# A convolution's weight forms: one of them made by TensorE, the rest by VectorE alone

## The edit

VectorE makes the sum of the end taps and both parts' differences; GpSimd keeps only the streams, and starts the first one at once. TensorE makes the form of point 2 as three float32 products of the raw taps with the identity times 1, 2 and 4, which GpSimd fills, into one of three PSUM banks; two blocks are made before the first product, and that of block w + 2 behind the products of block w. VectorE's low part of this form reads PSUM. ScalarE takes two forms in one instruction where it took them singly. The factors -1/2, -1/6 and 1/6 of the forms move to the output sums.

```diff
@@ -290,14 +290,15 @@
 
         w_bufs = [at.cut(f"w_raw{i}", [128, TAPS, 2 * D]) for i, at in enumerate((*raw_at, h_raw))]
         w_raw = [w_bufs[i] for i in RAW_OF]
-        w_sum = y_raw.cut("w_sum", [128, 3, 2 * D])
+        w_sum = y_raw.cut("w_sum", [128, 2, 2 * D])
         w_ends = g_raw.cut("w_ends", [128, 2 * D])
-        w_minus, w_plus, w_two = w_sum[:, 0], w_sum[:, 1], w_sum[:, 2]
+        w_plus, w_minus = w_sum[:, 0], w_sum[:, 1]
+        eyes = y_raw.cut("eyes", [128, TAPS, 128])
 
         consts_in, norm_in, ones_set = sem("c_consts_in"), sem("norm_in"), sem("c_ones_set")
         w_in = [sem(f"w_in{i}") for i in range(3)]
-        w_ends_ready, w_signs, w_twos, w_hi, w_lo, w_lo_ends = (
-            sem(x) for x in ("w_ends_ready", "w_signs", "w_twos", "w_hi", "w_lo", "w_lo_ends"))
+        w_ends_ready, w_signs, w_twos, w_hi, w_lo, eyes_set = (
+            sem(x) for x in ("w_ends_ready", "w_signs", "w_twos", "w_hi", "w_lo", "eyes_set"))
         zeros_set, x_in = sem("zeros_set"), [sem(f"x_in{i}") for i in range(2)]
         diff_ready, stream_ready, mix_ready, s_hi, s_lo = (
             sem(x) for x in ("diff_ready", "stream_ready", "mix_ready", "s_hi", "s_lo"))
@@ -314,6 +315,14 @@
         SUMS = 8
         FREED = 1, 3, 4, 7, 8
 
+        def ends(tile):
+
+            return tile[:, 0::TAPS - 1]
+
+        def two_bank(w):
+
+            return bank[NF + w % (8 - NF)]
+
         def conv_bank(s, i):
 
             return bank[(NF * s + i) % 8]
@@ -327,7 +336,6 @@
                 prior = [v for v in range(w) if RAW_OF[v] == i]
                 if prior:
                     sp.wait_ge(w_lo, 3 * (prior[-1] + 1))
-                    sp.wait_ge(w_lo_ends, 2 * (prior[-1] + 1))
                 for k, name in enumerate(("W1T", "W2T")):
                     sp.dma_start(w_raw[w][:, :, k * D:(k + 1) * D], a[name][:, w]).then_inc(w_in[i], 16)
 
@@ -386,14 +394,11 @@
                 act.wait_ge(w_in[RAW_OF[w]], 32 * (RAW_OF[:w].count(RAW_OF[w]) + 1))
                 if w == NW - 1:
                     act.wait_ge(w_lo, 3 * w)
-                    act.wait_ge(w_lo_ends, 2 * w)
-                for f, src in ((0, raw[:, 0]), (4, raw[:, 2])):
-                    act.activation(conv_w[0][:, w, f], src, ACT.Copy).then_inc(w_hi, 1)
+                act.activation(conv_w[0][:, w, 0::NF - 1], ends(raw), ACT.Copy).then_inc(w_hi, 1)
                 act.wait_ge(w_signs, 2 * w + 2)
-                act.activation(conv_w[0][:, w, 1], w_plus, ACT.Copy, scale=G_SCALE[1]).then_inc(w_hi, 1)
-                act.activation(conv_w[0][:, w, 2], w_minus, ACT.Copy, scale=G_SCALE[2]).then_inc(w_hi, 1)
-                act.wait_ge(w_twos, 2 * w + 2)
-                act.activation(conv_w[0][:, w, 3], w_two, ACT.Copy, scale=G_SCALE[3]).then_inc(w_hi, 1)
+                act.activation(conv_w[0][:, w, 1:3], w_sum, ACT.Copy).then_inc(w_hi, 1)
+                act.wait_ge(w_twos, w + 1)
+                act.activation(conv_w[0][:, w, 3], two_bank(w)[:], ACT.Copy).then_inc(w_hi, 1)
                 if w in FIRST:
                     high(FIRST.index(w))
             act.wait_ge(consts_in, 3 * 16)
@@ -416,7 +421,12 @@
         def _(pool):
             pool.memset(neg_half[:], -0.5).then_inc(ones_set, 1)
             pool.memset(eps[:], LN_EPS).then_inc(ones_set, 1)
-            pool.wait_ge(ones_set, 2)
+            for k in range(TAPS):
+                pool.memset(eyes[:, k], 0.0).then_inc(ones_set, 1)
+            pool.wait_ge(ones_set, 2 + TAPS)
+            for k in range(TAPS):
+                pool.affine_select(out=eyes[:, k], in_=eyes[:, k], compare_op=ALU.not_equal, fill=float(2 ** k), base=0,
+                                   pattern=[[-1, 128]], channel_multiplier=1).then_inc(eyes_set, 1)
 
             def streams(k):
 
@@ -430,17 +440,8 @@
                 pool.wait_ge(diff_ready, k + 1)
                 pool.tensor_tensor(stream[:, :, 1], stream[:, :, 3], stream[:, :, 1], ALU.subtract).then_inc(stream_ready, 1)
 
-            for w in range(NW):
-                raw = w_raw[w]
-                pool.wait_ge(w_in[RAW_OF[w]], 32 * (RAW_OF[:w].count(RAW_OF[w]) + 1))
-                wait(pool, w_signs, 2 * w)
-                pool.tensor_tensor(w_ends, raw[:, 0], raw[:, 2], ALU.add).then_inc(w_ends_ready, 1)
-                for i, (f, tap) in enumerate(((0, 0), (4, 2))):
-                    pool.wait_ge(w_hi, NF * w + i + 1)
-                    pool.tensor_tensor(conv_w[1][:, w, f], raw[:, tap], conv_w[0][:, w, f].bitcast(F32), ALU.subtract
-                                       ).then_inc(w_lo_ends, 1)
-                if w in FIRST:
-                    streams(FIRST.index(w))
+            for k in range(2):
+                streams(k)
 
             def inv_std(i, n, out):
                 pool.wait_ge(mv_ready[i], T * n + T)
@@ -480,17 +481,22 @@
             for w in range(NW):
                 raw = w_raw[w]
                 dve.wait_ge(w_in[RAW_OF[w]], 32 * (RAW_OF[:w].count(RAW_OF[w]) + 1))
+                wait(dve, w_signs, 2 * w)
+                dve.tensor_tensor(w_ends, raw[:, 0], raw[:, 2], ALU.add).then_inc(w_ends_ready, 1)
+                dve.wait_ge(w_ends_ready, w + 1)
                 wait(dve, w_lo, 3 * w)
-                dve.scalar_tensor_tensor(w_two, raw[:, 1], 2.0, raw[:, 0], ALU.mult, ALU.add).then_inc(w_twos, 1)
-                dve.wait_ge(w_ends_ready, w + 1)
                 dve.tensor_tensor(w_plus, w_ends, raw[:, 1], ALU.add).then_inc(w_signs, 1)
                 dve.tensor_tensor(w_minus, w_ends, raw[:, 1], ALU.subtract).then_inc(w_signs, 1)
-                dve.wait_ge(w_twos, 2 * w + 1)
-                dve.scalar_tensor_tensor(w_two, raw[:, 2], 4.0, w_two, ALU.mult, ALU.add).then_inc(w_twos, 1)
-                for i, (f, src) in enumerate(((1, w_plus), (2, w_minus), (3, w_two))):
-                    dve.wait_ge(w_hi, NF * w + i + 3)
-                    dve.scalar_tensor_tensor(conv_w[1][:, w, f], src, G_SCALE[f], conv_w[0][:, w, f].bitcast(F32),
-                                             ALU.mult, ALU.subtract).then_inc(w_lo, 1)
+                dve.wait_ge(w_hi, 3 * w + 1)
+                dve.tensor_tensor(conv_w[1][:, w, 0::NF - 1], ends(raw), conv_w[0][:, w, 0::NF - 1].bitcast(F32), ALU.subtract
+                                  ).then_inc(w_lo, 1)
+                dve.wait_ge(w_signs, 2 * w + 2)
+                dve.wait_ge(w_hi, 3 * w + 2)
+                dve.tensor_tensor(conv_w[1][:, w, 1:3], w_sum, conv_w[0][:, w, 1:3].bitcast(F32), ALU.subtract
+                                  ).then_inc(w_lo, 1)
+                dve.wait_ge(w_hi, 3 * w + 3)
+                dve.tensor_tensor(conv_w[1][:, w, 3], two_bank(w)[:], conv_w[0][:, w, 3].bitcast(F32), ALU.subtract
+                                  ).then_inc(w_lo, 1)
                 if w in FIRST:
                     mix(FIRST.index(w))
                     low(FIRST.index(w))
@@ -506,12 +512,12 @@
                 k = SUMS * n
                 dve.wait_ge(comp_done, NF * n + 1)
                 wait(dve, h_ready, n)
-                dve.tensor_tensor(y[:, 1], m1, bias12[0:TOK], ALU.add).then_inc(out_sum, 1)
+                dve.scalar_tensor_tensor(y[:, 1], m1, G_SCALE[1], bias12[0:TOK], ALU.mult, ALU.add).then_inc(out_sum, 1)
                 dve.wait_ge(comp_done, NF * n + 2)
                 dve.wait_ge(out_sum, k + 1)
-                dve.tensor_tensor(y[:, 2], m2, y[:, 1], ALU.add).then_inc(out_sum, 1)
+                dve.scalar_tensor_tensor(y[:, 2], m2, G_SCALE[2], y[:, 1], ALU.mult, ALU.add).then_inc(out_sum, 1)
                 dve.wait_ge(out_sum, k + 2)
-                dve.tensor_tensor(y[:, 1], y[:, 1], m2, ALU.subtract).then_inc(out_sum, 1)
+                dve.scalar_tensor_tensor(y[:, 1], m2, -G_SCALE[2], y[:, 1], ALU.mult, ALU.add).then_inc(out_sum, 1)
                 dve.wait_ge(comp_done, NF * n + 3)
                 dve.tensor_tensor(y[:, 0], m0, y[:, 2], ALU.add).then_inc(out_sum, 1)
 
@@ -520,9 +526,9 @@
                 k = SUMS * n
                 dve.wait_ge(comp_done, NF * n + 4)
                 dve.wait_ge(out_sum, k + 4)
-                dve.tensor_tensor(y[:, 0], m3, y[:, 0], ALU.add).then_inc(out_sum, 1)
-                dve.scalar_tensor_tensor(y[:, 1], m3, 2.0, y[:, 1], ALU.mult, ALU.add).then_inc(out_sum, 1)
-                dve.scalar_tensor_tensor(y[:, 2], m3, 4.0, y[:, 2], ALU.mult, ALU.add).then_inc(out_sum, 1)
+                dve.scalar_tensor_tensor(y[:, 0], m3, G_SCALE[3], y[:, 0], ALU.mult, ALU.add).then_inc(out_sum, 1)
+                dve.scalar_tensor_tensor(y[:, 1], m3, 2.0 * G_SCALE[3], y[:, 1], ALU.mult, ALU.add).then_inc(out_sum, 1)
+                dve.scalar_tensor_tensor(y[:, 2], m3, 4.0 * G_SCALE[3], y[:, 2], ALU.mult, ALU.add).then_inc(out_sum, 1)
                 dve.wait_ge(comp_done, NF * n + 5)
                 dve.wait_ge(out_sum, k + 7)
                 dve.tensor_tensor(y[:, 2], m4, y[:, 2], ALU.add).then_inc(out_sum, 1)
@@ -588,6 +594,17 @@
```

(13 more changed lines are left out.)

## The computation

```
def _conv1d(x, W, b):
    y = lax.conv_general_dilated(x, W, window_strides=(2,), padding=((PAD, PAD),), dimension_numbers=('NCH', 'OIH', 'NCH'))
    return y + b[None, :, None]
x = jnp.transpose(h, (0, 2, 1))                    # (32, 256, 750)
y1 = jnp.transpose(_conv1d(x, W1, b1), (0, 2, 1))
y2 = jnp.transpose(_conv1d(x, W2, b2), (0, 2, 1))
gate = jax.nn.sigmoid(adpfactor * y2)
x_out = y1 * gate
...                                                # layer norm, silu
h = h + attention(layernorm(h))
h = h + ffn(layernorm(h))
```

## Baseline

| | before |
|---|---|
| time, median of 3 | 2319.67 us (2317.32 to 2322.51) |
| profiled execution: its own time; its span | 2322.35 us; 2320.6 us |
| PE busy | 2157.1 us (93%) |
| DVE, ACT, POOL busy | 1794.7 (77%), 970.2 (42%), 873.6 us (38%) |

### Its profile

How to read it: one execution, slowest core, us unless ns; L and a number is a source line. 1 busy time by engine, 2 the same in 40 slices (tenths; PEclk the granted TensorE clock), 3 DMA queues, 4 the chain that set the end, 5 groups by cost and what they waited for, 6 DMA issues and landing times. The chain is left out here.

```text
span 2320.6 us, 28757 instructions
## 1 busy us (share of the span) xinstructions
PE 2157.1 (93%) x10820; PEld 1805.1 (78%) x10820; DVE 1794.7 (77%) x2444; ACT 970.2 (42%) x1235; POOL 873.6 (38%) x859
## 2 busy tenths in 40 slices
PE   3899999999999999689999998699999989997999
PEld 2677777777777777477888887588878877887999
DVE  8877676667767667588888887377779989997776
ACT  3211111111111111245555554577659977654554
POOL 6533433333433333254333343133223323223554
PEclk8899999999999999799999999799999999998999
DMA  3111111111111111412222222377547768777993
GB/s 113 59 41 40 41 48 46 40 40 40 40 46 42 40 40 34 121 34 80 81 81 80 80 81 67 116 254 251 222 186 279 279 259 294 283 279 254 309 307 114
DMA packets 88941, 298.33 MB, mean 129 GB/s; under 512 B 10562, under 2 KB 50754, under 8 KB 77282
## 3 DMA queue, kind: packets, MB, share of 16 engines
q1 hardware_dynamic: 88384, 296.22, 36.9%
q10 hardware_dynamic: 418, 0.26, 0.1%
HBM read 159.74 MB, written 136.70 MB: 128 GB/s over the span
## 5 line engine op out<-in xcount | busy, mean ns | idle before, releaser
L587 PE MATMUL conv_bank<-conv_w,s_part 128*125 128x512 f32 x3840 | 903.0, 397 | 47.4 <-DVE s_part L477 23.2
L587 PEld LDWEIGHTS conv_bank<-conv_w,s_part 128*125 128x125 f32 x3840 | 719.2, 187 | 230.8 <-DVE conv_w L492 24.1
L1412 PE MATMUL ffn_pair<-x_part,gu_w 128*128 128x500 f32 x2592 | 596.4, 392 | 24.8 <-POOL x_part L1272 14.8
L1412 PEld LDWEIGHTS ffn_pair<-x_part,gu_w 128*128 128x128 f32 x2592 | 489.6, 190 | 131.5 <-POOL x_part L1272 15.8
L427 POOL TENSOR_TENSOR stream<-x_raw 128x252 f32<-128x252 f32 x320 | 218.9, 716 | 349.7 <-DVE s_part L477 349.7
L1272 POOL TENSOR_TENSOR x_part<-x_full,x_part 128x1000 fp32r<-128x1000 f32 x72 | 182.2, 2531 | 402.6 <-ACT x_full L1205 361.5
L382 ACT ACTIVATE s_part<-stream 128x1260 fp32r<-128x1260 f32 x64 | 80.4, 1257 | 425.6 <-PE conv_bank L587 400.6
L477 DVE TENSOR_TENSOR s_part<-stream,s_part 128x1260 fp32r<-128x1260 f32 x64 | 94.1, 1471 | 194.6 <-ACT s_part L382 194.6
L902 PE MATMUL att_bank<-qkv_w,xnT 128*125 128x256 f32 (+1 forms) x1152 | 213.2, 344 | 10.4 <-DVE head_m L857 9.6
L1570 PE MATMUL down_bank<-down_w,o_part 128*125 128x256 f32 x1728 | 205.7, 282 | 14.5 <-DVE o_part L1558 14.5
L1570 PEld LDWEIGHTS down_bank<-down_w,o_part 128*125 128x125 f32 x1728 | 205.5, 187 | 14.9 <-DVE o_part L1558 14.9
(11 more groups left out here) (178 smaller groups left out, 2858.2 us busy)
## 6 DMA issues: line engine op xcount, KB each, us to landing
g_dram<-g SPq DMA_DIRECT2D x24, 1500.0 KB, 5.9
g<-g_dram SPq DMA_DIRECT2D x24, 1500.0 KB, 6.2
o_dram<-g SPq DMA_DIRECT2D x21, 1500.0 KB, 5.9
x_raw<-in_xT SPq DMA_DIRECT2D x128, 187.5 KB, 2.5
h_dram<-h SPq DMA_DIRECT2D x64, 336.0 KB
h_rows<-h_dram SPq DMA_DIRECT2D x64, 336.0 KB
gs_dram<-gs SPq DMA_DIRECT2D x24, 750.0 KB, 3.9
gs_rows<-gs_dram SPq DMA_DIRECT2D x24, 750.0 KB, 7.4
```

What stands on the lines that cost most here:

```text
L587: mm = pe.matmul(conv_bank(s, i)[0:TOK], s_part[a_][:, c, ph, POS[i], grp:grp + TOK], conv_w[b_][:, w, POS[i]], start=(first and j == 0), ...
L1412: mm = pe.matmul(dst, gu_w[a_][:, c, w0:w0 + 128], parts[b_][:, c], start=(c == 0 and i == 0), stop=(c == CH - 1 and i == 2))
```

## Forecast, written ahead of the run

VectorE, full at 7.4 us a block, bounds the stretch before TensorE runs gapless; TensorE then paces at 6.6 us. The stretch falls from 59.8 to 50 us; with earlier starts about 11 us less, 2309 us, range 2299 to 2317.

## On the chip

Run time went down by 0.98%.

The time fell from 2319.95 us to 2297.15 us, medians of four runs each; the ratio is 0.9902, 95% interval 0.9884 to 0.9921. The profiled execution took 2298.82 us with a span of 2297.1 us.

What follows compares the result with a forecast made beforehand.

Steps and rivals of the forecast that it cites:

- That VectorE was full because GpSimd worked beside it: Weight blocks before: VectorE full at 7.4 us a block, its low parts 1.29 us each beside GpSimd, sums 0.68 us.
- VectorE's 5.2 us a block after: Weight blocks after: VectorE keeps three sums and five low parts, about eight times 0.65 us, 5.2 us a block.
- TensorE's 6.6 us a block over seven periods: First to last block's products: float32 products 2.9 us plus fifteen products 3.70 us make TensorE the slower engine.
- The 4 us added for VectorE's part of the second stream: Same stretch: some 4 us for VectorE's second-stream work, added to seven periods of 6.6 us, giving 50 us.
- The first product moved 2 us: Start of the convolution: GpSimd makes the first stream at once, so the first product moves from 23.22 to about 21 us.
- The sum: Whole gain: 10 us from first to last block's products, plus the earlier first product and second row's stream, about 11 us.
- The way to slower, TensorE at the pace of its first block: Weight blocks: TensorE stays at 6.45 us, float32 part 5.1 us, 11.6 us a block, 2339 us; chance of slower 0.08.
- The output sums stay as long as they are: Output sums: claimed to keep their length under the change.

## Review

### Why the gain was forecast at half its size

**The main cause.** VectorE set the pace of the eight weight blocks, at 7.4 us or more for all but one, while TensorE waited; the change takes VectorE to 4.95 us a block by two parts, and so hands the pace to TensorE at 6.0 us. With GpSimd kept out of the blocks and VectorE making all sums, the kernel took 2308.25 us (by its ratio to the kernel before 12.5 us of gain, 8.6 to 16.2); with TensorE making the form of point 2 and GpSimd back in the blocks, 2311.52 us (9.5 us, 6.3 to 12.8); with both, 2297.15 us (22.8 us); with neither, and only the factors moved and the instructions merged, 2324.32 us, against 2321.18 us of the kernel before beside it. The two parts add up to about the whole; which is the larger is not shown.

**That VectorE was full because GpSimd worked beside it: right.** It was read from low parts of 1.29 us beside 0.68 us sums. The kernel before shows it in one more place. GpSimd was still while VectorE made the low parts of the seventh of the eight blocks, since the last raw block had not arrived; timeline of VectorE:

```profile
71.62 1.89 DVE L492 SCALAR_TENSOR_TENSOR conv_w<-w_sum,conv_w 128x512 fp32r<-128x512 f32 x3
73.62 1.79 DVE L484 SCALAR_TENSOR_TENSOR w_sum<-w_raw 128x512 f32<-128x512 f32 x1
```

The three took 1.89 us instead of 3.9, and that block 5.5 us (68.14 to 73.62) instead of 7.4. With GpSimd out of the blocks, VectorE did all the sums and low parts, more than before, in 6.0 us a block instead of 7.4. A VectorE operation with both inputs in SBUF took 2.3 to 2.9 us instead of 0.68 where it ran into a GpSimd instruction of about 2.4 us. The Trainium skill's "SBUF — State Buffer" (Who interferes with whom) says that a VectorE instruction with two SBUF inputs contends with a GpSimd instruction that reads SBUF. The same page of the Trainium skill (SBUF: two separate sides) says that whichever of the two starts first holds the shared ports for the whole of its instruction. A VectorE operation of 2.91 us that started 0.11 us behind a GpSimd instruction of 2.47 us agrees with both.

**VectorE's 5.2 us a block after: right.** It measured 4.95 us.

**TensorE's 6.6 us a block over seven periods: too high, and the float32 products counted in one period too many.** Where nothing disturbed it a block measured 6.0 us. The forecast took 0.98 us for a float32 product from the attention and 3.70 us for fifteen products; after, the weight loads of successive float32 records (24.72, 25.15, 25.58 us) lie 0.43 us apart, two to a product, 0.86 us, and the products of neighbouring blocks overlap at their ends. The six periods with float32 products took 38.4 us (19.23 to 57.62) instead of 39.6, the first and the one with the wait being longer than 6.0 us, at 7.2 and 7.3. The seventh period has no float32 products at all, because those of a block are made two blocks ahead and there are only eight blocks: it took 3.9 us (the last block's products start at 61.50), not 6.6. The Trainium skill's "FP8 and Floating Point Precision" (TensorE Precision Notes) gives a true float32 product four passes; 0.86 us against 0.235 us for the fp32r product of the same width (903.0 us / 3840 in the page before) is a factor of 3.7, near it.

**The 4 us added for VectorE's part of the second stream: the step that failed in its logic, and the largest single error of this stretch.** The forecast made TensorE the slower engine and still added VectorE's extra work to TensorE's time. Once TensorE paces, VectorE gains 1 us a block on it, and the mix, the wait and the low part of the second stream (3.84 us) cost TensorE a wait of 0.67 us, about 1 us over the two periods around it. Where VectorE made the form of point 2 again and paced at 6.0 us, the same work made TensorE wait 6.13 us, and no other wait between blocks was over 3.36 us. That is one reason why undoing either part alone costs 10 to 13 us: it takes away the slack, not only the operations.

**The first product moved 2 us: undersized.** It moved 4.0 us, from 23.22 to 19.23. GpSimd starts the first stream at 10.13 us instead of 12.46 and finishes it 2.9 us sooner, so VectorE begins to mix it at 14.71 us instead of 17.64. The other 1.1 us come from the last mixing operation: it took 1.47 us before, beside GpSimd's sum of end taps for the next block, and takes 0.41 us now.

**The sum.** From the first product to the second row's start (its stream's low part done) 64.8 us went to 46.6, 18.2 us; with the 4.0 us ahead of it 22.2 us, as the end of the convolution shows (22.4 us). The forecast had 10 us and 2 us, put together as about 11. From the first product to the last block's it had 50 us, and 42.3 were measured (19.23 to 61.50). Of the 7.9 us between them, 4 are the term for the second stream, 2.7 the last period, and 1.2 the other six.

**The way to slower, TensorE at the pace of its first block: did not come.** With short waits TensorE held the full clock, 1.00 from 23 to 90 us against 0.82 (to 60 us) and 0.77 before, and a block took 6.0 us where this step counted 11.6. The first block, at 0.77, took 7.2. Nor was the clock the gain: unread float32 products added to the kernel before raised it to 0.84 and 0.89 in these two stretches and left the time at 2320.36 us, ratio 0.9997 (0.9988 to 1.0007).

**The output sums stay as long as they are: right.** Each takes 0.68 to 0.69 us with the factor and without.

### What to carry to other kernels

When work moves from an engine that sets the pace to one that waits, find the new pace engine, and then add only its own times, step by step: count which steps carry the moved work (here six periods of seven). What the other engine does beside is nearly free as long as it runs ahead (0.67 us of waiting for 3.84 us of work), and is waited for as soon as both need the same time per step. GpSimd was not a free helper for VectorE: two-input operations on SBUF beside each other cost VectorE more than the share that GpSimd took off it, 7.4 us a block with help against 6.0 us without. The low clock of the waiting TensorE was a sign of the wait and not the cost; it counts again once TensorE sets the pace, as its first block after shows (7.2 us at 0.77).

### What the runs showed that was not expected

An operation of VectorE that reads one of its inputs from PSUM kept its time beside GpSimd. Timeline of the kernel after, block 7's forms beside the streams of GpSimd (L437, five instructions from 55.45 to 61.11 us):

```profile
55.45 5.66 POOL L437 TENSOR_TENSOR stream<-x_raw 128x252 f32<-128x252 f32 x5 [28.68 <-DMA x_raw<-in_xT]
55.84 1.10 DVE L489 TENSOR_TENSOR w_sum<-w_ends,w_raw 128x512 f32<-128x512 f32 x1
...
56.85 1.65 DVE L491 TENSOR_TENSOR conv_w<-w_raw,conv_w 128x1024 fp32r<-128x1024 f32 x1
...
60.00 0.68 DVE L498 TENSOR_TENSOR conv_w<-conv_bank,conv_w 128x512 fp32r<-128x512 f32 x1
```

The sum goes from 0.68 to 1.10 us and the end low parts from 1.22 to 1.65, while the low part of the form that TensorE left in PSUM stays at 0.68 (as it does at 24.91 us, beside the second stream). So TensorE's form takes two operations off VectorE and shields a third; the shield by itself was not tried.

In the kernel before, merging two GpSimd instructions into one, together with the moved factors and the other merges, made VectorE's blocks slower, not faster: one operation took 2.91 us beside the merged instruction of 2.47 us, and a block 7.6 us instead of 7.4.
